# Whole chunks of a streamed matrix loaded as two halves, on two DMA queues instead of one

### Which function is being tuned?

```python
def reference(x, adj, W):                 # (8192, 64), (8192, 8192), (64, 128)
    h = jnp.maximum(_layernorm(x, axis=-1), 0.0)
    deg = jnp.sum(adj, axis=1, keepdims=True)
    nb_agg = adj @ h / jnp.maximum(deg, 1.0)
    out = jnp.concatenate([h, nb_agg], axis=1) @ W.T
    return x + jax.nn.relu(out)
```

### What was edited?

Each load of a whole chunk is issued as two loads of 128 rows of 16 KB: the left half of each partition's row by SyncE, the right half by ScalarE, each on its own DMA queue and with the same two waits. The slot's semaphore counts 32 for a chunk instead of 16. ScalarE's four first loads come after `square(0)` of the layer norm. In the seventh group, from its third chunk on, SyncE issues both halves, one after the other. The loads in `TAIL` stay as they are.

```diff
--- before.py
+++ after.py
@@ -149,12 +149,18 @@
         def slot(k):
             return ring[:, k % SLOTS * CHUNK:(k % SLOTS + 1) * CHUNK]
 
+        def left(rows):
+            return rows[:, 0:CHUNK // 2]
+
+        def right(rows):
+            return rows[:, CHUNK // 2:CHUNK]
+
         def of_slot(k):
             return range(k % SLOTS * S, k % SLOTS * S + S)
 
         def landed(g, k):
 
-            return g * (16 * NCH // SLOTS) + 16 * (k // SLOTS + 1)
+            return g * (32 * NCH // SLOTS) + 32 * (k // SLOTS + 1)
 
 
         HALF, QUARTER = PIECE // 2, PIECE // 4
@@ -175,21 +181,28 @@
             for c in range(CH):
                 sp.dma_start(xh[:, c * CW:(c + 1) * CW], x[:, c * CW:(c + 1) * CW]).then_inc(x_landed[c], 16)
             for k in range(SLOTS):
-                sp.dma_start(slot(k), chunks[0, k]).then_inc(slot_landed[k], 16)
-
-            def reload(g, k, src):
+                sp.dma_start(left(slot(k)), left(chunks[0, k])).then_inc(slot_landed[k], 16)
+
+            def reload(g, k, *srcs):
 
                 sp.wait_ge(pieces_used, g * NP + (k + 1) * S)
                 sp.wait_ge(pieces_added, g * NP + (k + 1) * S)
-                sp.dma_start(slot(k), src).then_inc(slot_landed[k % SLOTS], 16)
-
+                for rows, src in srcs:
+                    sp.dma_start(rows(slot(k)), rows(src)).then_inc(slot_landed[k % SLOTS], 16)
+
+
+            for k in range(2):
+                reload(0, k, (left, chunks[0, k + SLOTS]))
             with sp.Fori(0, LAST - 1) as g:
-                for k in range(NCH):
+                for k in range(2, NCH):
                     ahead = k + SLOTS
-                    reload(g, k, chunks[g, ahead] if ahead < NCH else chunks_ahead[g, ahead - NCH])
-            for k in range(NCH):
+                    reload(g, k, (left, chunks[g, ahead] if ahead < NCH else chunks_ahead[g, ahead - NCH]))
+                for k in range(2):
+                    reload(g + 1, k, (left, chunks_ahead[g, k + SLOTS]))
+            for k in range(2, NCH):
                 ahead = k + SLOTS
-                reload(LAST - 1, k, chunks[LAST - 1, ahead] if ahead < NCH else last_chunks[0, ahead - NCH])
+                src = chunks[LAST - 1, ahead] if ahead < NCH else last_chunks[0, ahead - NCH]
+                reload(LAST - 1, k, (left, src), (right, src))
             for i, (at, width) in enumerate(TAIL):
                 m = at // CHUNK
                 if at % CHUNK == 0:
@@ -270,6 +283,10 @@
 
             x_out(0)
             square(0)
+
+            act.wait_ge(x_landed[CH - 1], 16)
+            for k in range(SLOTS):
+                act.dma_start(right(slot(k)), right(chunks[0, k])).then_inc(slot_landed[k], 16)
             x_out(1)
             square(1)
             root_of_var(0)
@@ -301,9 +318,23 @@
                 act.wait_ge(acc_read, n + 2)
                 nc.scalar.copy(quarters_sb[:, :], quarters[:, :]).then_inc(quarters_read, 1)
 
+            def reload(g, k, src):
+
+                act.wait_ge(pieces_used, g * NP + (k + 1) * S)
+                act.wait_ge(pieces_added, g * NP + (k + 1) * S)
+                act.dma_start(right(slot(k)), right(src)).then_inc(slot_landed[k % SLOTS], 16)
+
+            for k in range(2):
+                reload(0, k, chunks[0, k + SLOTS])
             with act.Fori(0, LAST - 1) as g:
-                copy_aggregate(g * NP + NP)
+                for k in range(2, NCH):
+                    ahead = k + SLOTS
+                    if k == NCH - 1:
+                        copy_aggregate(g * NP + NP)
+                    reload(g, k, chunks[g, ahead] if ahead < NCH else chunks_ahead[g, ahead - NCH])
                 copy_quarters(g)
+                for k in range(2):
+                    reload(g + 1, k, chunks_ahead[g, k + SLOTS])
                 act.wait_ge(finished, g + 2)
                 act.dma_start(out[g], x_t[:, bass.ts(g, C)]).then_inc(out_stored, 16)
```

### What does the profiler show before the change?

The page is one execution under the profiler, slowest core; times in us unless marked ns, Lnnn a source line. Parts: engine busy times, 40 slices in busy tenths (PEclk is TensorE's granted clock), DMA queues, the critical chain, the costliest instruction groups (busy, mean ns, idle before and its releaser), DMA issues.

```text
span 652.1 us, 6433 instructions
## 1 busy us (share of the span) xinstructions
PE 557.9 (86%) x2644; PEld 190.6 (29%) x2644; DVE 560.3 (86%) x309; ACT 51.4 (8%) x84; POOL 3.0 (0%) x21
## 2 busy tenths in 40 slices
PE   4789999878798787878798697986988889999996
PEld 3643332222222222222222132221322224523332
DVE  6799897988989699896998969799697987959897
ACT  5640000000000000000000000000000042200000
POOL 1000000000000000000000000000000000000000
PEclk9699999899898998999999998998998979999999
DMA  9999999999999999999999999999999999999991
GB/s 356 430 403 412 425 438 430 422 434 440 426 440 430 430 430 434 426 430 442 426 434 432 432 426 438 426 438 430 432 426 437 426 432 434 429 432 421 423 416 66
DMA packets 13006, 272.88 MB, mean 418 GB/s; under 512 B 1729, under 2 KB 1985, under 8 KB 4033
## 3 DMA queue, kind: packets, MB, share of 16 engines
q1 hardware_dynamic: 11376, 270.54, 96.8%
q10 hardware_dynamic: 1616, 2.16, 0.9%
HBM read 270.60 MB, written 2.10 MB: 418 GB/s over the span
## 4 chain that ended last, share of the span: by engine, by line
DMA 52%; PE 39%; DVE 6%; ACT 1%; issue 1%; SPq 0%; DVEq 0%
DMA ring<-adj 52%; PE agg L532 22%; PE x_tr L555 6%; PE agg L543 5%; DVE lead L478 3%; PE p_mm L507 2%; PE x_tr L596 1%; DVE acc L401 1%; PE x_tr L564 1%; DMA proj<-x 1%; ACT proj L262 1%; PE h_tr L495 1%; PE h_tr L516 1%; DVE proj L359 1%; PE p_mm L516 1%
## 5 line engine op out<-in xcount | busy, mean ns | idle before, releaser
L532 PE MATMUL agg<-ring,proj 128*64 128x512 f32 x1792 | 407.7, 610 | 50.1 <-DMA ring<-adj 50.1
L401 DVE TENSOR_TENSOR acc<-acc,ring 128x2048 f32<-128x2048 f32 x141 | 323.2, 2292 | 43.8 <-DMA ring<-adj 38.9
L532 PEld LDWEIGHTS agg<-ring,proj 128*64 128x64 f32 x1792 | 126.9, 140 | 326.3 <-issue 248.1
L401 DVE TENSOR_TENSOR lead<-lead,ring 128x2048 f32<-128x2048 f32 x46 | 105.4, 2292 | 18.3 <-DMA ring<-adj 16.8
L555 PE MATMUL x_tr<-ring,ones 128*32 128x512 f32 x224 | 31.1, 705 | 20.0 <-DMA ring<-adj 20.0
L543 PE MATMUL agg<-ring,x_t 128*64 128x512 f32 x192 | 43.3, 596 | 1.4 <-issue 0.7
L298 ACT COPY agg_sb<-agg 128x512 f32<-128x512 f32 x9 | 5.3, 586 | 446.4 <-PE agg L532 406.1
L429 DVE RECIPROCAL tmp_sb<-tmp_sb 128x512 f32<-128x512 f32 (+1 forms) x9 | 27.0, 2998 | 0.3
L401 DVE TENSOR_TENSOR lead<-ring 128x2048 f32<-128x2048 f32 x9 | 20.6, 2290 | 3.1 <-DMA ring<-adj 2.6
L543 PEld LDWEIGHTS agg<-ring,x_t 128*64 128x64 f32 x192 | 13.4, 137 | 29.3 <-issue 27.4
L401 DVE TENSOR_TENSOR acc<-lead,ring 128x2048 f32<-128x2048 f32 x9 | 20.6, 2289 | 0.5 <-issue 0.2
(11 more groups left out here) (75 smaller groups left out, 154.6 us busy)
## 6 DMA issues: line engine op xcount, KB each, us to landing
ring<-adj SPq DMA_DIRECT2D x56, 4096.0 KB, 28.9
ring<-adj_parts SPq DMA_DIRECT2D x4, 4096.0 KB, 26.7
ring<-adj_parts SPq DMA_DIRECT2D x4, 2048.0 KB, 20.3
ring<-adj_parts SPq DMA_DIRECT2D x6, 1024.0 KB, 23.4
proj<-x SPq DMA_DIRECT2D x4, 512.0 KB, 5.8
out<-x_t ACTq DMA_DIRECT2D x7, 256.0 KB, 14.3
ring<-adj_parts SPq DMA_DIRECT2D x3, 512.0 KB, 25.8
ring<-adj_parts SPq DMA_DIRECT2D x2, 256.0 KB, 21.9
```

Of the source, the lines that this page charges most:

```text
L401: nc.vector.tensor_tensor(to[:, :], so_far[:, :], piece(j), ALU.add).then_inc(pieces_added, grown)
L532: last = nc.tensor.matmul(agg[half * D:(half + 1) * D, :], proj_of((k * S + i) * TP + t), at[:, t, half, :], start=(k == i == t == 0), sto ...
```

### How long did it take before?

| what | value |
|---|---|
| time, median of 3 runs | 652.2 us |
| the profiled execution's own time | 653.9 us |
| span of the profile | 652.1 us |
| TensorE busy | 557.9 us, 86% |
| VectorE busy | 560.3 us, 86% |
| ScalarE busy | 51.4 us, 8% |
| DMA over the span | 272.88 MB, 418 GB/s, 13,006 packets |
| loads of whole chunks | 56 + 4 of 4096 KB, 28.9 and 26.7 us from issue to landing (median) |
| chain of work that ended last | DMA 52%, PE 39%, DVE 6% |

### What was expected?

The prediction took the kernel to be bound by its loads, with DMA engines always busy at 431 GB/s. It summed 652.2 us + 2 (smaller rows) + 1 (ScalarE's start) to about 655 us, with a range of 647 to 661 us.

### Faster or slower?

Slower: a run takes 1.2% more time than it did.

The change made the kernel slower: 659.34 us, the median of five runs (658.85 to 661.38), against 651.84 us for the kernel before on the same chip (five runs). The ratio is 1.0119, with a 95% interval of 1.0100 to 1.0138, or 7.5 us by the medians.

A forecast was written before the change was run, and what follows sets the result against it.

The forecast's parts named there:

- Its sum of 3 us: Whole kernel: 2 us for smaller rows plus 1 us for ScalarE's first loads, added to 652.2 us; output stores counted nothing.
- the term for the rows: Chunk loads: 16 KB rows instead of 32 KB, twice the packets; 1% or 6 us if per packet, counted as 2 us.
- the term for ScalarE's start: Layer norm: ScalarE issues four loads, the first chunk is released about 1 us later, and this passes to the end.
- the output stores behind right halves count nothing: ScalarE's queue: output stores queue behind right halves; only the last wait for them matters, counted as nothing.
- The way to the other side: Load stream: two queues fill small gaps, rate up 1% to 435 GB/s, about 647 us; chance of faster 0.25.

### Why was the prediction wrong?

The prediction was 655 us, with 647 to 661 us. The direction was right, but the size was wrong: 659.34 us, 7.5 us over before instead of 3. That the time still lies in the range owes nothing to the terms of the sum, as a good part of the loss is one that the prediction put at nothing. Its sum of 3 us comes near the 3.5 us that smaller rows alone cost, but by luck: the term for the rows was too small, and the term for ScalarE's start did not come.

**The step that failed: the output stores behind right halves count nothing.** The prediction saw that stores would share ScalarE's queue with the right halves, and asked only how late a store would land. The other direction matters: what a store does to the loads behind it. The DMA engines alternate between the two queues packet by packet (203 against 210 packets from 147 to 157 us, with 2.97 against 1.25 MB), so the first looped store's 128 rows of 2 KB let a whole left half go ahead. From then on the right half of a chunk landed about 7 to 16 us behind the left one (164.8 against 155.0 us at the first such chunk), though both were issued at the same time, and the chunk can be used only when both are there. The bytes kept their rate, 429 GB/s. But the critical chunk, the fifth of the seventh group, behind which TensorE waits for no load until its final stage, landed at 539.2 us instead of 530.6 us, and the end moved with it. The term that was put at nothing is worth 2.1 us by the medians, or 2.9 us by the ratios, which is what splitting the stores between the queues gave back.

**Main cause.** The loss has two parts of about equal size: rows half as long, and a lag of the right halves behind the left ones, which the output stores on ScalarE's queue make. The lag is the part that the prediction left out. With both halves of every chunk on SyncE's queue, so that no lag is possible, the kernel took 656.02 us: 3.5 us over the 652.53 us of the kernel before in the same comparison, the price of rows half as long in twice as many loads. The changed kernel moves the same packets, ends its last load at the same time (643.9 against 644.1 us), and takes 659.34 us: the other 3.3 us by the medians, or 4.3 us by the ratios (1.0119 against 1.0053), come from the second queue. That the stores make the lag is shown by splitting each looped store between the queues, 64 rows on each: the halves then land together, and the critical chunk lands at 534.6 us. The time is 657.24 us (ratio 1.0075, interval 1.0050 to 1.0100); that interval only touches the one of the changed kernel (1.0100 to 1.0138), so the size of this gain is less sure than the lag itself. The 1.2 us between the split stores and the one queue are not settled; the intervals overlap.

**The cost of smaller rows was undersized.** The prediction worked out 6 us from the rate of the smallest loads, and counted 2 us. No run shows a ground for 2 us: with both halves on one queue the rows cost 3.5 us, and two queues hid nothing of it, with 429 GB/s from 60 to 500 us on one queue and on two. By the traces a row of 32 KB takes 1218 ns and two of 16 KB take 1230 ns. With both halves on one queue a chunk's landing fell from 1.9 us behind the kernel before (199.1 against 197.2 us) to 3.1 us behind (356.9 against 353.8 us) over 16 chunks, about 0.07 us for each, and the last load ended 4.1 us late (644.1 against 640.0 us). The Trainium skill, "DMA: Bandwidth & Descriptors", section "Issuing engines are not separate DMA queues", says that issuing from several engines at once saves only the sequencer's own time to start a DMA. The two equal rates agree with it.

**The 1 us at the start did not come.** The prediction had ScalarE's four issues in the layer norm release the first chunk 1 us later. They took 1.81 us, but ScalarE's idle times behind them took up all of that: the first reload was issued at 47.4 us, against 47.5 us before. The stretch from 45 to 50 us had a DMA share of 0.80, against 0.75.

**The way to the other side**, gaps between packets closed by a second queue for 647 us, had nothing to close: from 300 to 400 us the DMA share was 1.00 before and 1.01 after.

### What carries over to other kernels?

A transfer that is split over two queues is complete only when the slower queue is, and here the two queues stayed level only as long as they carried the same packets. A few small rows on one of them, a store of 128 rows of 2 KB, let the other run ahead by as many rows of 16 KB, and nothing pulled them level again while both had work. So put equal packets on both, or keep the loads on one queue if it already keeps the DMA engines busy: none of the splits tried here was faster than whole chunks on one queue. For the time of a stream look at when the last part of a piece lands, and not only at the rate. The sign here was five microseconds in which both compute engines stood idle while the DMA engines moved 426 GB/s.

### What did the runs show of the hardware that was not expected?

Loads of 64 neighbouring partitions on each of two queues, together covering all 128, ran at 216 to 223 GB/s in all, where loads of 128 partitions ran at 429 to 432. Two queues did not add up to the full rate. It was 211 GB/s where SyncE issued both halves on its one queue, so the width of 64 partitions goes with the half rate, and not the second queue. The Trainium skill, "SBUF — State Buffer", section "Door 1: The DMA port swizzle (why `[64,N]` ≈ `[32,N]`)", says that DMA bandwidth depends on how many of SBUF's 16 ports the partitions of a transfer reach. The half rate fits that; why two such loads at once, one on each half of the partitions, gain nothing is not shown by a run here.
